# Four buffers of split messages and 157 edge tiles in a graph network kernel

## The diff under test

Every message is split: `whole` is never true, so each tile has both halves and two fp32r matmuls a window. There are four buffers of halves instead of two and a whole one, kept in another place in SBUF, and ScalarE writes tile t once the sums of tile t - 4 are done. The loops of all engines over the last group of tiles end at tile 156. The fallback path for other inputs, which does not run here, gets its counts adjusted.

```diff
@@ -71,19 +71,24 @@
 def closes(j, r, s):
 
     if isinstance(j, int) and 2 * j + s == NT - 1:
-        return r == 2 * EPW - 1
+        return r == (RT - 1) % (2 * EPW)
     return r == EPW * (s + 1) + MARGIN - 1
 
 
+def tiles_of(j):
+
+    return range((RT - 1) % (2 * EPW) + 1 if isinstance(j, int) and j == NT // 2 - 1 else 2 * EPW)
+
+
 def whole(r):
 
 
-    return r % 4 == 1
+    return False
 
 
 def splits(j, r):
 
-    return 2 * EPW * 3 // 4 * j + sum(not whole(i) for i in range(r + 1)) - sum(not whole(i) for i in range(r + 1, 0))
+    return 2 * EPW * j + sum(not whole(i) for i in range(r + 1)) - sum(not whole(i) for i in range(r + 1, 0))
 
 
 def parts(t):
@@ -304,8 +309,8 @@
         edge_attr_raw = at(W_AT + NODE, "edge_attr_raw", [P, 2, D])
         edge_attr_split = at(W_AT + NODE + 4096, "edge_attr_split", [P, 2, 2, D], F32R)
         edge_z_row = at(X_AT + 4096 + 6144, "edge_z_row", [P, D])
-        messages = at(X_AT + 4096, "messages", [P, 2, 2, D], F32R)
-        message_whole = at(X_AT + 4096 + 4096, "message_whole", [P, D])
+        messages = at(ADJ_AT + 6 * MAT, "messages", [P, 4, 2, D], F32R)
+        message_whole = at(ADJ_AT + 6 * MAT + 4096, "message_whole", [P, D])
         onehot_dst_r = at(X_AT + 12288, "onehot_dst_r", [P, 8, 2, P], F32R)
         w_edge_split = at(FREE + 8192, "w_edge_split", [P, 2, D], F32R)
         w_edge_raw = at(FREE + 8192, "w_edge_raw", [P, 2, D])
@@ -341,7 +346,7 @@
         O_MLP1 = NT
         B_MLP1 = NT
 
-        GEN_T, GEN_U, GEN_M = ET, ET - 1, sum(not whole(t) for t in range(ET))
+        GEN_T, GEN_U, GEN_M = RT, RT - 1, sum(not whole(t) for t in range(RT))
         GEN_W = NT
         GEN_G = ET // 4
         GEN_EA, GEN_GA = 16 * (ET // 8), 16 * (ET // 8)
@@ -735,7 +740,7 @@
             g.wait_ge(table_rows_stored[0], 16 * (NT // 2))
             g.wait_ge(table_rows_stored[1], 16 * (NT // 2))
 
-            for t in range(ET):
+            for t in range(RT):
                 need(g, edge_z_ready, t - 7)
                 g.indirect_dma_start(gathered(t), None, x3_table[:, :],
                                      bass.IndirectOffsetOnAxis(ap=src_index[:, t:t + 1], axis=0)).then_inc(rows_gathered[t % 8], 16)
@@ -1024,11 +1029,11 @@
                                w3_raw[:, bass.ds(q, 1)].rearrange("p k f -> p (k f)")).then_inc(weights_hi, 1)
 
             def edges_hi(j):
-                for r in range(2 * EPW):
+                for r in tiles_of(j):
                     t = 2 * EPW * j + r
                     need(a, edge_z_ready, t + 1)
-                    need(a, message_summed, t - 1)
-                    to = message_whole[:] if whole(r) else messages[:, r % 2, 0]
+                    need(a, message_summed, t - 3)
+                    to = message_whole[:] if whole(r) else messages[:, r % 4, 0]
                     nc.scalar.activation(to, psum_bank[r % 4], ACT.Relu).then_inc(message_hi, 1)
                     if r % 4 == 3 and not (isinstance(j, int) and j == NT // 2 - 1 and r >= 2 * EPW - 5):
                         ahead = (r + 1) // 4 + 1
@@ -1515,9 +1520,9 @@
                 nc.vector.tensor_tensor(flat(w3_lower[:, bass.ds(q, 1)]), flat(w3_raw[:, bass.ds(q, 1)]),
                                         flat(w3_upper[:, bass.ds(q, 1)]).bitcast(F32), ALU.subtract).then_inc(weights_split, 1)
 
-            def message_lo(t, b, bank):
+            def message_lo(t, at):
                 need(v, message_hi, t + 1)
-                nc.vector.scalar_tensor_tensor(messages[:, b, 1], psum_bank[bank], 0.0, messages[:, b, 0].bitcast(F32), ALU.max,
+                nc.vector.scalar_tensor_tensor(messages[:, at, 1], psum_bank[at], 0.0, messages[:, at, 0].bitcast(F32), ALU.max,
                                                ALU.subtract).then_inc(message_ready, 1)
 
             def dst_onehots(j, r):
@@ -1535,20 +1540,20 @@
                                             dst_in_pair[:, bass.ds(t + i, step)].unsqueeze(2).to_broadcast(shape), ALU.is_equal)
 
             def edges_lo(j):
-                for r in range(2 * EPW):
+                for r in tiles_of(j):
                     t = 2 * EPW * j + r
                     v.wait_ge(rows_gathered[r % 8], 16 * (4 * j + r // 8 + 1))
                     need(v, edge_embedded, t + 1)
                     nc.vector.tensor_tensor(psum_bank[r % 4], psum_bank[r % 4], gathered(r), ALU.add).then_inc(edge_z_ready, 1)
                     if not (isinstance(j, int) and t == 0) and not whole(r - 1):
-                        message_lo(t - 1, (r + 1) % 2, (r + 3) % 4)
-                    if r % 4 == 3 and not (isinstance(j, int) and t + 1 >= ET):
+                        message_lo(t - 1, (r + 3) % 4)
+                    if r % 4 == 3 and not (isinstance(j, int) and t + 1 >= RT):
                         dst_onehots(j, r + 1)
                     if r % 4 == 3 and not isinstance(j, int):
                         w3_lo(8 * (j - 1) + r // 4)
             dst_onehots(0, 0)
             window_loop(v, edges_lo)
-            message_lo(ET - 1, 1, 3)
+            message_lo(RT - 1, (RT - 1) % 4)
 
             v.wait_ge(edge_window_copied, NT)
             general = v.value_load(flag[0:1, 0:1], min_val=0, max_val=4 * ET * P)
@@ -1954,9 +1959,9 @@
 
 
             def scatter(j):
-                for r in range(2 * EPW):
+                for r in tiles_of(j):
                     t = 2 * EPW * j + r
-                    if not (isinstance(j, int) and t + AHEAD >= ET):
+                    if not (isinstance(j, int) and t + AHEAD >= RT):
                         embed_at(j, r + AHEAD)
                     if whole(r):
                         need(pe, message_hi, t + 1)
@@ -1970,8 +1975,8 @@
                             last = nc.tensor.matmul(psum_bank[4 + w % 2], onehot_dst_r[:, r % 8, i].bitcast(F32),
                                                     message_whole[:], start=first, stop=final)
                         else:
-                            nc.tensor.matmul(psum_bank[4 + w % 2], onehot_dst_r[:, r % 8, i], messages[:, r % 2, 0], start=first, stop=False)
-                            last = nc.tensor.matmul(psum_bank[4 + w % 2], onehot_dst_r[:, r % 8, i], messages[:, r % 2, 1], start=False,
+                            nc.tensor.matmul(psum_bank[4 + w % 2], onehot_dst_r[:, r % 8, i], messages[:, r % 4, 0], start=first, stop=False)
+                            last = nc.tensor.matmul(psum_bank[4 + w % 2], onehot_dst_r[:, r % 8, i], messages[:, r % 4, 1], start=False,
                                                     stop=final)
                         if final:
                             last.then_inc(edge_window_done, 1)
```

## The computation

```python
edge_emb = edge_attr @ W_edge + b_edge           # (20000, 128) @ (128, 512)
msg = jax.nn.relu(node_feats[src] + edge_emb)    # (20000, 512)
aggr = jax.ops.segment_sum(msg, dst, num_segments=N)
h = (1.0 + eps) * node_feats + aggr
...
```

## Where the time went without the edit

| what | value |
|---|---|
| median of three runs | 1569.6 us (1568.18 to 1573.66) |
| profiled execution, its own time | 1571.08 us |
| its span | 1569.4 us |
| mean granted clock of TensorE | 0.972 |
| PE busy | 1465.5 us (93%) |
| DVE busy | 885.9 us (56%) |
| ACT busy | 499.8 us (32%) |
| POOL busy | 388.2 us (25%) |

### Profiler output for the unedited kernel

How to read it: one execution, slowest core, us unless ns; L and a number is a source line. 1 busy time by engine, 2 the same in 40 slices (tenths; PEclk the granted TensorE clock), 3 DMA queues, 4 the chain that set the end, 5 groups by cost and what they waited for, 6 DMA issues and landing times.

```text
span 1569.4 us, 19700 instructions
## 1 busy us (share of the span) xinstructions
PE 1465.5 (93%) x6718; PEld 1156.2 (74%) x6718; DVE 885.9 (56%) x1461; ACT 499.8 (32%) x852; POOL 388.2 (25%) x529
## 2 busy tenths in 40 slices
PE   6989999999999999999999999769999988999995
PEld 4668787887887887878878788646666657878884
DVE  7676513234234333333355737668989965996654
ACT  7760312122122122122232311135555533232220
POOL 1001000100101000012100202378888852442111
PEclk9999899999999999999999999979999999999997
DMA  2011212114114113135432201168777762100111
GB/s 110 1 68 41 81 54 81 53 47 154 53 47 160 47 47 114 40 125 217 183 126 56 52 7 54 49 218 252 246 248 252 242 179 76 41 28 27 41 41 47
DMA packets 52366, 157.16 MB, mean 100 GB/s; under 512 B 7888, under 2 KB 8400, under 8 KB 49488
## 3 DMA queue, kind: packets, MB, share of 16 engines
q1 hardware_dynamic: 33104, 93.41, 17.5%
q0 software_dynamic: 19200, 62.93, 12.1%
HBM read 124.86 MB, written 31.46 MB: 100 GB/s over the span
## 4 chain that ended last, share of the span: by engine, by line
PE 75%; DVE 11%; issue 4%; POOL 3%; ACT 3%; DMA 3%; DVEq 0%; ACTq 0%; SPq 0%; POOLq 0%
PE banks L1849 14%; PE banks L1851 14%; PE banks L1850 14%; PE banks L1914 11%; PE banks L1837 3%; PE banks L1801 3%; PE banks L1947 3%; PE banks L1973 2%; PE banks L1712 1%; POOL gathered_more L740 1%; PE banks L1974 1%; PE banks L1970 1%; DVE banks L1542 1%; PE banks L1867 1%; PE banks L2041 1%
## 5 line engine op out<-in xcount | busy, mean ns | idle before, releaser
L1849 PE MATMUL banks<-w_first,x_agg_split 128*128 128x512 f32 x400 | 161.6, 404 | 4.5 <-DVE x_agg_split L1462 2.5
L1851 PE MATMUL banks<-w_first,x_agg_split 128*128 128x512 f32 x400 | 157.7, 394 | 0.0
L1850 PE MATMUL banks<-w_first,x_agg_split 128*128 128x512 f32 x400 | 157.5, 394 | 0.0
L696 POOL DMA_DIRECT2D g_spill<-g_out x40 | 21.9, 547 | 494.9 <-DVE r_out L1345 464.2
L1849 PE MATMUL banks<-w_hi,split 128*128 128x512 f32 x320 | 132.2, 413 | 11.0 <-DVE split L1586 5.9
L1849 PE MATMUL banks<-w_second,h_transposed 128*128 128x512 f32 x320 | 125.7, 393 | 6.9 <-DVE h_transposed L1334 6.9
L1851 PE MATMUL banks<-w_hi,split 128*128 128x512 f32 x320 | 127.6, 399 | 0.0
L1850 PE MATMUL banks<-w_lo,split 128*128 128x512 f32 x320 | 127.0, 397 | 0.0
L1851 PE MATMUL banks<-w_second,h_transposed 128*128 128x512 f32 x320 | 125.5, 392 | 0.0
L1850 PE MATMUL banks<-w_second,h_transposed 128*128 128x512 f32 x320 | 125.3, 392 | 0.0
L1340 DVE TENSOR_TENSOR h_nodes<-banks,bias_first 128x512 f32<-128x512 f32 x40 | 27.6, 691 | 145.4 <-PE banks L1851 137.2
(11 more groups left out here) (241 smaller groups left out, 3259.6 us busy)
## 6 DMA issues: line engine op xcount, KB each, us to landing
w_stage<-in_w_dram SPq DMA_DIRECT2D x8, 2048.0 KB, 8.0
g_spill<-g_out POOLq DMA_DIRECT2D x40, 256.0 KB, 2.3
r_spill<-r_out POOLq DMA_DIRECT2D x40, 256.0 KB, 2.6
g_raw<-g_spill SPq DMA_DIRECT2D x8, 1280.0 KB, 8.5
r_ring<-r_spill SPq DMA_DIRECT2D x40, 256.0 KB, 2.7
edge_attr_raw<-in_edge_attr_dram SPq DMA_DIRECT2D x40, 256.0 KB, 2.7
w_raw<-in_w_dram SPq DMA_DIRECT2D x32, 256.0 KB, 4.0
x_for_residual<-x_spill SPq DMA_DIRECT2D x20, 256.0 KB, 2.6
```

The source lines that it names most:

```text
L1849: nc.tensor.matmul(out, xh[:, c], wh[:, k, :], start=start and k == 0, stop=False)
L1850: nc.tensor.matmul(out, xh[:, c], wl[:, k, :], start=False, stop=False)
L1851: last = nc.tensor.matmul(out, xl[:, c], wh[:, k, :], start=False, stop=stop and k == KT - 1)
```

## Expected

The prediction took two limits side by side to bound the edge stage, GpSimd's chain and one through TensorE and VectorE, only the latter lifted. It summed 1569.6 - 4.95 + 0.3 = 1565.0 us, range 1560 to 1571.

## Timing with the edit

The edit hardly moved the run time (-0.49%).

| kernel | median | runs |
|---|---|---|
| before | 1569.51 us | 9 (1564.65 to 1573.66) |
| changed | 1561.41 us | 9 (1556.30 to 1570.96) |

The ratio is 0.9951, with a 95% interval of 0.9932 to 0.9969: 7.7 us of 1569.5, between 4.9 and 10.7. The profiled execution of the changed kernel has a span of 1560.6 us, 8.8 us under the one before; the granted clock of TensorE is 0.972 in both.

The account below looks back on a forecast made before the run.

Parts of the forecast that it names:

- GpSimd sets the stage: Edge stage: a chain entering and leaving on GpSimd (gather per tile, subtraction every fourth) sets it, 1.55 us a tile.
- the three gathers lay on the path that ends it: End of the edge stage: dropping the last three gathers takes 4.95 us off the path setting the end.
- near the end of the stage the chain of waits is on GpSimd alone: Late edge stage: GpSimd alone carries the chain, 16 tiles in 24.77 us, 1.55 us a tile.
- freeing TensorE and the buffers gives back no more than 2 us: 96 middle tiles: without whole fp32 messages and two-buffer wait, at most 96 x 0.02 = 2 us returns.
- a chain through TensorE and VectorE beside GpSimd's: Middle of the edge stage: a second limit, 25.10 us for 16 tiles, 1.57 a tile; only this one is lifted.
- I expect VectorE to eat what the buffers give back: Middle stretch: VectorE's added subtractions cancel the buffers' gain of at most 2 us, within a microsecond.
- 0.3 us of loss: Last term of the forecast sum, + 0.3 us, after VectorE's added work is set against the buffers' gain.
- VectorE's work: Middle stretch: 45.73 + 8 x 0.60 = 50.5 us for 32 tiles, so VectorE is full at about 1.58 us a tile.
- The risk named: Middle 96 tiles: full VectorE holds gather buffers longer, delaying GpSimd 0.1 us each, 9.6 us, giving 1574; no separate chance given.

## Looking back

### Why the prediction was right, and where it was wrong

**The outcome.** The change made the kernel faster by 7.7 us (4.9 to 10.7). The main cause is the three empty tiles that are no longer gathered: with the loops ended at tile 156 and nothing else changed, the edge stage (from the first gather to the first sum of the next part) was 5.6 us shorter in the trace (4.6 in a second one), and the time fell by the ratio 0.9965 and, timed again, 0.9951. The rest is about 1.6 us of pace (the time from the first gather to that of tile 156), which the messages brought: with all 160 tiles and the new messages it was 241.9 us instead of 243.5. By time that kernel was 4 to 6 us under the kernel before in its medians; the traces do not show where more than 1.6 would come from, and that stays open.

**Right: GpSimd sets the stage, and the three gathers lay on the path that ends it.** The prediction gave GpSimd 1.55 us a tile and the skip 4.95 us. The trace after has exactly that: the last gather starts 6.55 us earlier after the first one, 4.95 of it by the missing gathers. In ten traces of the kernel before, the changed kernel and four variants, the pace less the stretched gathers and the waits named below is 240.3 to 240.6 us. Work taken away from GpSimd shows it too: with its subtraction for the edge attributes cut from 512 columns to 16, and nothing taken from the other engines, tile 156 came after 229.95 us instead of 241.87, and the time fell to 1549.8 us. Only 1.6 of these 11.9 us were won in tiles 48 to 127, where VectorE is as good as level with GpSimd.

**Misread on the way: "near the end of the stage the chain of waits is on GpSimd alone".** In the 24.77 us that the 1.55 us a tile was taken from, the chain of the kernel before leaves GpSimd, and comes back only at 1273.35 us:

```profile
1257.19 4.69 DMA gathered<-x_table,src_index
1265.13 1.72 PE banks L1970 x4
```

The figure holds all the same, because GpSimd's own timeline has no gap over 0.31 us in that stretch, but the chain does not show it.

**Right: freeing TensorE and the buffers gives back no more than 2 us.** Measured were 1.6. The prediction had it as a chain through TensorE and VectorE beside GpSimd's; what reached GpSimd was one wait, of its subtraction for the upper half of the edge attributes that ScalarE makes: 2.8 and 1.5 us in two traces of the kernel before, and none after. The seven waits of the first trace each end 3.00 us after TensorE began four records of whole fp32 messages on the chain. Either half of the message change removes them: with every message split but two buffers, and with four buffers but every fourth message whole again, they are gone as well. In the latter TensorE was busy 177.8 of 190 us in the middle, against 165.8 in the changed kernel, so with four buffers that busy time does not matter to GpSimd's waits. Both variants have a longer pace (243.9 and 244.6 us) only through stretched gathers.

**Wrong in size: "I expect VectorE to eat what the buffers give back".** The sum had 0.3 us of loss in this place; measured was a gain of 1.6 us. The term that was mis-sized is VectorE's work: 45.73 us busy in 50, plus 8 more operations of 0.60 us, was taken as 50.5 us for 32 tiles, 1.58 us a tile. (The prediction gives no working for its 0.3: 50.5 against the 50.2 us of two periods of 25.10 is 0.3 us for 32 tiles, so 1 us for 96.) Measured, with GpSimd's subtraction cut short so that VectorE sets the pace, it is 24.6 us for 16 tiles, 1.54 a tile. An operation of VectorE lasts 0.68 us in the trace, but the next one starts 0.60 us behind it; busy time counts the last 0.08 us too where no operation follows at once, so an engine with gaps looks fuller than it is. VectorE was indeed full (50.00 of 50 us), as forecast, but full at 1.54 us it stays under GpSimd's 1.55, and so it delays nothing by its additions. The gain of up to 2 us that the prediction gave and took back was nearly all kept.

**Not seen: the weight split of VectorE holds up gathers.** The risk named was that a full VectorE would free the gather buffers late and lose 0.1 us in each of the 96 middle tiles. In the changed kernel no gather waits for VectorE's additions longer than the 0.30 us that lie between any two gathers. VectorE does cost GpSimd time, but in another way: a gather that starts in the first half microsecond of a weight split (VectorE's subtraction of the weights of the last part, raw minus upper half) is stretched, by up to 0.53 us. In the changed kernel that is 1.4 and 1.7 us in two traces, in the kernel before 0.3 and 1.7, in the variants with two buffers or with whole messages 3.4 and 4.1 us. Among the kernels with new messages this alone orders the paces.

**The sum.** 1565.0 us was forecast, 1561.4 measured. Of the 3.6 us between them, 1.9 is the term above (0.3 lost, 1.6 won); the skip gave 0.3 to 0.7 us more than its 4.95 in two comparisons of traces (the stage 6.84 us shorter with 1.6 of pace, and 5.6 with the skip alone) and 0.3 less in a third (4.6). What is left of it is about 1 us, no more than the measurement leaves open; in the profiled pair 1.2 us of the 8.8 lie ahead of the first gather, where nothing was changed.

### What to carry to other kernels

Count what a stage's slowest issuer must do for each tile before counting busy shares: here GpSimd, with 25% of the span, set the pace of a sixth of it, and 20 us off TensorE bought at most the 1.5 to 2.8 us that GpSimd had waited, while three dropped gathers bought 5. An engine's limit is better read as the spacing of its operations times their number than as its busy time plus something. When two parts of a change are worth little, compare stage lengths in the traces, since whole times of one kernel moved by 8 us between granted clocks of 0.970 and 0.978. And of a wait, ask whether it is longer than the gap that the engine leaves anyway.

### What the runs showed of the hardware

- A gather issued on GpSimd takes 0.95 us, and the next one starts 0.30 us behind it. It takes longer when it starts 0.02 to 0.50 us after VectorE began an operation with both inputs in SBUF (the weight split, raw minus upper half, 0.68 us): in 60 gathers over 1.0 us in ten traces it ends 1.49 to 1.50 us after that operation began. With GpSimd's subtraction cut to 16 columns, ten gathers took 1.36 to 1.37 us and ended 1.54 to 1.67 us after it began; what all 70 share is that they end 0.81 to 0.84 us after the record of the split ends. A gather that began ahead of the split was not slowed, nor were three that began 0.01 to 0.03 us behind it; beside these three the split took 0.73 to 0.75 us. Apart from the first gather of the stage (1.08 us in each trace), no gather was over 1.0 us without a split; the other operations of VectorE in the stage have one input in PSUM. The Trainium skill says in "SBUF — State Buffer", section "Who interferes with whom", that a VectorE instruction with two SBUF inputs contends with a GpSimd instruction that reads SBUF; the trace agrees, if the gather's read of its indices (they lie in SBUF) is what waits, which no run here shows by itself.
- A matmul of whole fp32 messages, 128x512, is recorded as two and takes 0.86 us (in the kernel before, four records from 1240.37 us on the chain last 1.72 us), while fp32r matmuls of that size follow each other every 0.23 us, 0.46 us for two, at a granted clock of 1.00 in these stretches.
- The time of one kernel goes with TensorE's mean granted clock: the kernel before took 1571.82 us at 0.970 and 1563.74 us at 0.978, though executions at one clock still differ by some us.
